# Four input and four result buffers in the 192-to-48 projection

**Profiler page.** One profiled execution on the slowest core, in us unless ns is written; L12 is line 12 of the kernel. 1 busy time (PEld: TensorE's weight loads), 2 busy tenths in 40 slices (PEclk: granted clock), 3 DMA queues, 4 the chain that ended last, 5 costly groups with the idle time before them and its releaser, 6 DMA issues. The chain is left out here.

```text
span 8331.0 us, 211248 instructions
## 1 busy us (share of the span) xinstructions
PE 6700.5 (80%) x86718; PEld 3521.8 (42%) x86718; DVE 2809.0 (34%) x4866; ACT 2277.2 (27%) x4814; POOL 1143.7 (14%) x2116
## 2 busy tenths in 40 slices
PE   0299898989988989889989899996664888775777
PEld 0144444444444444444444444452123566553222
DVE  7522222222222222222222222220006776753444
ACT  0133332333332333233323233331112444431000
POOL 0022221222222222222222122220000000000000
PEclk9999999989999999999999999997776999987888
DMA  8698988988989898889888899997972443543999
GB/s 341 212 221 209 222 197 217 219 201 216 222 205 215 215 211 218 212 206 219 214 217 205 214 222 213 231 228 204 249 194 59 104 116 90 115 101 108 348 345 338
DMA packets 1082414, 1727.17 MB, mean 207 GB/s; under 512 B 198045, under 2 KB 858318, under 8 KB 1033422
## 3 DMA queue, kind: packets, MB, share of 16 engines
q1 hardware_dynamic: 957646, 1313.15, 63.2%
q0 software_dynamic: 100352, 274.89, 12.3%
q10 hardware_dynamic: 23552, 125.85, 4.3%
HBM read 600.54 MB, written 293.86 MB: 107 GB/s over the span
## 5 line engine op out<-in xcount | busy, mean ns | idle before, releaser
L475 PE MATMUL ps_cv<-pa,mats 32*32 32x260 f32 x67584 | 1690.7, 400 | 456.1 <-issue 322.4
L407 POOL DMA_DIRECT2D gp<-gq x2112 | 1143.5, 561 | 4498.5 <-DVE gq L682 3843.7
L499 PE MATMUL ps_out<-gp,wout 128*128 128x256 f32 (+1 forms) x8448 | 1529.0, 387 | 69.2 <-issue 68.5
L682 DVE TENSOR_TENSOR gq<-ps_cv,gq 128x260 f32<-128x260 f32 (+1 forms) x2176 | 754.8, 410 | 2244.1 <-PE ps_cv L475 2236.5
L475 PEld LDWEIGHTS ps_cv<-pa,mats 32*32 32x32 f32 x67584 | 882.1, 105 | 1344.4 <-issue 1126.3
L499 PEld LDWEIGHTS ps_out<-gp,wout 128*128 128x128 f32 (+1 forms) x8448 | 1065.7, 164 | 522.7 <-issue 302.0
L450 PE MATMUL ps_in<-xs,wcur 128*128 128x512 f32 x2048 | 1129.3, 675 | 28.8 <-DVE bcur L724 24.5
L586 ACT ACTIVATE gq<-ps_cv 128x260 f32<-128x260 f32 (+1 forms) x2176 | 645.7, 383 | 1553.0 <-PE ps_cv L475 1541.2
L563 ACT ACTIVATE ha<-ps_in,bcur 128x512 f32<-128x512 f32 x1024 | 651.9, 689 | 1253.6 <-PE ps_in L453 1253.6
L696 DVE TENSOR_TENSOR xr<-ps_out,xr 128x512 f32<-128x512 f32 (+2 forms) x400 | 270.5, 676 | 1708.7 <-PE ps_out L499 1697.2
L959 PE MATMUL ps_o<-oc,w 96*96 96x512 f32 x1024 | 524.9, 673 | 148.5 <-DMA oc<-cat_scratch 112.4
(11 more groups left out here) (147 smaller groups left out, 3642.5 us busy)
## 6 DMA issues: line engine op xcount, KB each, us to landing
pa<-ha SPq DMA_DIRECT2D x2048, 130.0 KB
gp<-gq POOLq DMA_DIRECT2D x2048, 130.0 KB
pa<-ha SPq DMA_DIRECT2D x2048, 129.5 KB
st_x<-x SPq DMA_DIRECT2D x32, 3072.0 KB, 10.0
yin<-y_scratch SPq DMA_DIRECT2D x64, 1536.0 KB, 9.3
oy<-y_scratch SPq DMA_DIRECT2D x64, 1536.0 KB, 14.6
out<-oo ACTq DMA_DIRECT2D x64, 1536.0 KB, 13.8
xs<-x SPq DMA_DIRECT2D x128, 512.0 KB
```

The lines of the kernel that those rows point to most:

```text
L407: pool.dma_start(gp[q][:, 2 * c + n, pos, 0:w], gq[pos:P:4, c, 4 * n:4 * n + 4, 0:w]).then_inc(g_in[c], 16)
L475: mm = nc.tensor.matmul(ps_cv[i][B * j:B * j + B, 0:w], mats[B * i:B * i + B, dr, 8 * k + u, :], pa[B * i:B * i + B, k, u, dr * W:dr * W + w],
L499: mm = nc.tensor.matmul(out[at, lo * n:(lo + 1) * n].rearrange("p (r qy w) -> p r qy w", qy=1 if tail else 2, w=PC), wout[:, a, P:P + Q] i ...
L682: ins = nc.vector.tensor_tensor(g, ps_cv[i][:, 0:w], g, ALU.mult)
```

**Timings so far.**

| | us |
|---|---|
| time before, median of 3 runs | 8336.22 (8323.74 to 8355.0) |
| the profiled execution's own time | 8332.79 |
| its span | 8331.0 |
| TensorE busy in the span | 6700.5 (80%) |
| line 859, matmuls of `layer1_in`, busy | 338.6 |
| line 859, idle before them | 174.4, of it 161.7 until a load of `yin` |
| first and last start of a matmul of line 859 | 5678.2 and 6183.8 |

**Computes.**

```python
x = x + _L0_conv_ref(_gn(x), ...)
x = x + _L1_conv_ref(_gn(x), ...)

def _forward(x, conv1_w, ...):            # inside _L1_conv_ref
    x1 = _c1x1(x, conv1_w)                # 192 -> 48 channels, a product at every pixel
    C1, C0 = (C // 4, C // 4 // 3)        # 48, 16
    x_0, x_05, x_1 = (x1[:, :C0], x1[:, C0:C1 - C0], x1[:, C1 - C0:C1])
    ...                                   # transforms of x_05 and x_1
    x_0o = _c1x1(x_0, conv_0_w, conv_0_b)
    return _c1x1(jnp.concatenate([x_0o, ifrft, x_1o], axis=1), conv2_w)
```

**Change tried.** Input buffers `yin`, result buffers `z` and their semaphores go from two to four. The loops over pairs of tiles become loops over four tiles, and the waits follow: a load waits for the tile four back instead of two back. The four PSUM tiles and the order of the matmuls, evictions and stores stay.

```diff
-        yin = [sb(f"yin{p}", [HALF, 2, px]) for p in range(2)]
-        z = [sb(f"z{p}", [TOP, half]) for p in range(2)]
+        yin = [sb(f"yin{p}", [HALF, 2, px]) for p in range(4)]
+        z = [sb(f"z{p}", [TOP, half]) for p in range(4)]
...
-        loaded = [sem(f"in_loaded{p}") for p in range(2)]
-        stored = [[sem(f"in_stored{p}_{k}") for k in range(4)] for p in range(2)]
+        loaded = [sem(f"in_loaded{p}") for p in range(4)]
+        stored = [[sem(f"in_stored{p}_{k}") for k in range(4)] for p in range(4)]
...
-                    with sp.Fori(0, per // 2) as i:
-                        for q in range(2):
-
-                            sp.wait_ge(mm1, b * (2 * per) + (i * 4 + 2 * q - 2) + SEED)
-                            sp.dma_start(yin[q][:], yv[:, b, :, bass.ds((i * 2 + q) * px, px)]).then_inc(loaded[q], 16)
+                    with sp.Fori(0, per // 4) as i:
+                        for q in range(4):
+
+                            sp.wait_ge(mm1, b * (2 * per) + (i * 8 + 2 * q - 6) + SEED)
+                            sp.dma_start(yin[q][:], yv[:, b, :, bass.ds((i * 4 + q) * px, px)]).then_inc(loaded[q], 16)
...
-                            pe.wait_ge(loaded[q], b * (8 * per) + i * 16 + 16)
+                            pe.wait_ge(loaded[q], b * (4 * per) + i * 16 + 16)
...
-                                p = ps[2 * q + c]
-                                pe.wait_ge(z_done, b * (2 * per) + (i * 4 + 2 * q + c - 3) + SEED)
+                                p = ps[2 * (q % 2) + c]
+                                pe.wait_ge(z_done, b * (2 * per) + (i * 8 + 2 * q + c - 3) + SEED)
...
-                                act.wait_ge(stored[q][k], b * (8 * per) + i * 16 + 16)
+                                act.wait_ge(stored[q][k], b * (4 * per) + i * 16 + 16)
...
-                                nc.scalar.activation(z[q][:, c * 512:(c + 1) * 512], ps[2 * q + c][:], ACT.Identity, bias=bcur[:, 0:1]).then_inc(z_done, 1)
+                                nc.scalar.activation(z[q][:, c * 512:(c + 1) * 512], ps[2 * (q % 2) + c][:], ACT.Identity, bias=bcur[:, 0:1]).then_inc(z_done, 1)
```

More of the change, by code:

```diff
@@ L849, in _ @@
                     pe.sem_inc(pe_turn, 1)
-                    with pe.Fori(0, per // 2) as i:
-                        for q in range(2):
-                            pe.wait_ge(loaded[q], b * (8 * per) + i * 16 + 16)
+                    with pe.Fori(0, per // 4) as i:
+                        for q in range(4):
+                            pe.wait_ge(loaded[q], b * (4 * per) + i * 16 + 16)
                             for c in range(2):
-                                p = ps[2 * q + c]
-                                pe.wait_ge(z_done, b * (2 * per) + (i * 4 + 2 * q + c - 3) + SEED)
+                                p = ps[2 * (q % 2) + c]
+                                pe.wait_ge(z_done, b * (2 * per) + (i * 8 + 2 * q + c - 3) + SEED)
                                 for h in range(2):
@@ L867, in _ @@
                     act.wait_ge(weights_set, b + 3)
-                    with act.Fori(0, per // 2) as i:
-                        for q in range(2):
+                    with act.Fori(0, per // 4) as i:
+                        for q in range(4):
                             for k in range(4):
-                                act.wait_ge(stored[q][k], b * (8 * per) + i * 16 + 16)
+                                act.wait_ge(stored[q][k], b * (4 * per) + i * 16 + 16)
                             for c in range(2):
-                                act.wait_ge(mm1, b * (2 * per) + (i * 4 + 2 * q + c + 1) + SEED)
-                                nc.scalar.activation(z[q][:, c * 512:(c + 1) * 512], ps[2 * q + c][:], ACT.Identity, bias=bcur[:, 0:1]).then_inc(z_done, 1)
-                            act.wait_ge(z_done, b * (2 * per) + (i * 4 + 2 * q + 2) + SEED)
+                                act.wait_ge(mm1, b * (2 * per) + (i * 8 + 2 * q + c + 1) + SEED)
+                                nc.scalar.activation(z[q][:, c * 512:(c + 1) * 512], ps[2 * (q % 2) + c][:], ACT.Identity, bias=bcur[:, 0:1]).then_inc(z_done, 1)
+                            act.wait_ge(z_done, b * (2 * per) + (i * 8 + 2 * q + 2) + SEED)
                             for k, (at, lo) in enumerate(((0, 0), (HI, half))):
-                                act.dma_start(x1v[C0:C1, b, bass.ds((i * 2 + q) * px + lo, half)], z[q][at + C0:at + C1, :]).then_inc(stored[q][2 * k], 16)
-                                act.dma_start(catv[0:C0, b, bass.ds((i * 2 + q) * px + lo, half)], z[q][at:at + C0, :]).then_inc(stored[q][2 * k + 1], 16)
-                for q in range(2):
+                                act.dma_start(x1v[C0:C1, b, bass.ds((i * 4 + q) * px + lo, half)], z[q][at + C0:at + C1, :]).then_inc(stored[q][2 * k], 16)
+                                act.dma_start(catv[0:C0, b, bass.ds((i * 4 + q) * px + lo, half)], z[q][at:at + C0, :]).then_inc(stored[q][2 * k + 1], 16)
+                for q in range(4):
                     for k in range(4):
-                        act.wait_ge(stored[q][k], nb * 8 * per + 16)
+                        act.wait_ge(stored[q][k], nb * 4 * per + 16)
             @block.vector
```

**Predicted.** The projection was taken as bound by transfers and the loop that allows them. Raising the DMA share from 0.92 to 1.03 cuts a tile from 7.9 to 7.1 us, saving 54 us: 8336 - 54, about 8280 us, range 8235 to 8322.

**After the run.** The kernel needs nearly the same time, 0.42% less.

The changed kernel takes 8299.26 us (median of 10 runs, 8273.22 to 8318.22) where the kernel before, run beside it, takes 8333.48 us (10 runs, 8315.25 to 8355.0). The ratio is 0.9958, with a 95% interval of 0.9943 to 0.9974: about 34 us less.

What follows compares the result with a forecast made beforehand.

Steps and rivals of the forecast that it cites:

- mechanism and place: 192-to-48 projection, about 505 us: two input buffers delay load issue and leave DMA holes; four buffers should close them.
- Everything else keeps its time: the same bytes, packets, matmuls and evictions: Outside the projection's load waits: no time changes, besides a short refill of TensorE at each of the eight images.
- The projection's own gain, 54 us by the sum: 192-to-48 projection: tile period falls from 7.9 to 7.1 us, saving 64 x 0.85 = 54 us over 64 tiles.
- The rise of the share to 1.03: Projection: mean DMA share rises from 0.92 to about 1.03, an estimate between that mean and the full pieces.
- The rate for each unit of share: Projection: tile period scaled by share alone, 7.9 x 0.92 / 1.03 = 7.1 us, starting from 249 GB/s.
- once a tile: Projection with two input buffers: once a tile the DMA share drops to 0.44 for 2 us.
- The four result buffers alone bring little: Projection: four result buffers by themselves gain little, since ScalarE waits for TensorE, not for stores; no size given.
- reads queued deeper might reach the 338 GB/s of the output projection: Projection: possible extra gain; at 338 GB/s the period would be 5.8 us and the gain 134 us; counted on less.
- The way to a slower time: Projection: stores compete with always-queued reads; at 240 GB/s a tile takes 8.2 us, giving 8355 us; chance of slower 0.02.

**Why the total fell within the range though one step failed.**

The prediction said 8280 us, a gain of 54 us, all of it in the 192-to-48 projection. The kernel took 8299.26 us, 34 us less than the kernel beside it (ratio 0.9958, 0.9943 to 0.9974). That lies in the range of 8235 to 8322 us, and the gain of 0.42% in the band to which the prediction gave the smaller chance (within 0.5%, at 0.36; faster by more, at 0.62). Two larger effects stand behind it, one in each direction. That the total is near the forecast is in part luck.

The main cause of the gain: more loads on their way. In the projection, with two input buffers, a load could be issued only when TensorE had done the tile before the previous one, and the DMA engines fell short again and again (in one piece of 2 us their busy share was 0.44). With four input buffers the DMA share, the mean busy share of the 16 DMA engines, went from 0.92 to 1.02, the rate from 249 to about 286 GB/s, and the projection from 505.6 to 436.8 us. Four input buffers with two result buffers gave about the same, 435.7 us; four result buffers with two input buffers left it at 506.9 us. That part of the prediction, mechanism and place, was right.

The main cause of the loss: 32 more instructions of ScalarE, in and behind the unrolled loop of the projection, moved all its later code. The transforms' loop, 293 instructions a turn on ScalarE, then had packets of code in every turn: 25 of 8 KB in five turns, where there had been none. ScalarE stood still for 6.73 and 5.93 us at the head of the loop, a turn went from about 158 to 168.6 us, and the transforms from 1463.1 to 1521.8 us. Moving the code of the unchanged two-buffer kernel by the same 32 instructions, with no other edit, gave the same 25 packets, transforms of 1520.7 us and a kernel slower by the ratio 1.0063 (1.0044 to 1.0082). Moving the four-buffer kernel by 16 more gave transforms of 1471.8 us, no packet of code in the turns, and a ratio to the kernel before of 0.992 (0.9893 to 0.9946).

Point by point:

- "Everything else keeps its time: the same bytes, packets, matmuls and evictions" was the step that failed. The work did stay the same, but its time did not: the transforms lost 58.7 us of the profiled execution, 54.4 of them in the five turns with packets of code. The prediction counted what each engine does, and not how many instructions the change adds ahead of a long loop.
- The projection's own gain, 54 us by the sum, measured 68.8 us. The rise of the share to 1.03 was right (1.02 to 1.03). The rate for each unit of share was mis-sized: it was taken as constant at 249 / 0.92 = 271 GB/s, and became 286 / 1.02 = 280. A tile took 436.8 / 64 = 6.8 us and not 7.1.
- That the share drops "once a tile" was misread. In pieces of 2 us from 5700 to 6060 us it fell below 0.8 in 25 places while 46 loads were issued, about once in two tiles. The forecast did not hang on it, as its sum went by the mean share of 0.92.
- "The four result buffers alone bring little" was right: ratio 1.0008 (0.9993 to 1.0024). Its reason, that ScalarE waits for TensorE and not for stores, held in the kernel before, where it waited 408.7 us for TensorE and the list of waits has none for a store, but not with four input and two result buffers: there ScalarE waited 300.8 us for stores, which did not lengthen the projection.
- That reads queued deeper might reach the 338 GB/s of the output projection was rightly counted low: 295 GB/s was the most in a stretch of 100 us (5750 to 5850 us).
- The way to a slower time, with stores and reads competing down to 240 GB/s, did not come: pieces of 2 us still fall to about 250 GB/s, but others at 301 to 324 stand beside them.
- The two misses nearly cancel, but the sum does not close. With 68.8 us gained and 50 to 58 us given back, only 11 to 19 us of a net gain would be left by the traces; the timed gain is 34 us and the profiled one 29.5 us. In the two profiled executions 12.8 and 6.8 us of the difference lie in stages with the same code, which vary by this much between executions. What fills the gap in the medians of ten runs each is not shown.

That the place of the loop decides is shown: ScalarE took 7.8 to 8.6 us from the branch to its next instruction when the same 293 instructions began at instruction 823 of its stream, and 0.2 to 0.3 us when they began at 791, 839 or 844. Why these places differ no run shows.

**What to carry to other kernels.**

Where a load is issued only when a buffer comes free and the DMA share shows holes, add input buffers first: they alone gave the 69 us of this stage (with two result buffers it took 435.7 us, with four 436.8). A change that unrolls a loop further moves the engine's later code, here by 32 instructions; before taking the result at its word, compare the duration of untouched loops and look for packets of the instruction queue inside them. If they appear, a few idle instructions ahead of the loop, in a stage where that engine waits anyway, can give the time back: with 16 of them the transforms took 50 us less here, in one profiled execution each.

**What the runs showed of the hardware.**

- A loop of 293 ScalarE instructions ran its turns with no packet of code, or with five packets of 8 KB in each, by its place alone. Beginning at instruction 791 (the kernel before), 839 (four input buffers and 16 idle instructions) or 844 (four input buffers, two result buffers and 24) it was free of them. Beginning at 823 it was not, with two buffers or with four. With the five packets the branch back took 7.8 to 8.6 us where it took 0.3, and a turn 8 to 12.5 us more.
- The DMA share passed 1.0 (1.02 to 1.03 over 100 us, 1.09 in a piece of 2 us), and the rate at about the same share varied: 246 GB/s at 1.11 and 340 at 1.06 in the kernel before, 324 GB/s at 1.09 in the one after.
